# Denominator products in batches of sixteen across head ends, with sixteen exponential buffers

**Profile.** The page is one execution under the profiler, slowest core; times in us unless marked ns, Lnnn a source line. Parts: engine busy times, 40 slices in busy tenths (PEclk is TensorE's granted clock), DMA queues, the critical chain, the costliest instruction groups (busy, mean ns, idle before and its releaser), DMA issues. The chain is left out here.

```text
span 5077.1 us, 67174 instructions; the slowest of 8 cores (5059.4 to 5077.1 us)
## 1 busy us (share of the span) xinstructions
PE 4821.0 (95%) x24864; PEld 2158.7 (43%) x24864; DVE 973.1 (19%) x1953; ACT 1362.9 (27%) x1641; POOL 406.9 (8%) x594
## 2 busy tenths in 40 slices
PE   6999999999999977999999995999899989999998
PEld 2444444444444433444444442444344434443443
DVE  0000000000000015332221110333223222332323
ACT  0000000000000036999999990020002000200011
POOL 2101022211121000000000000000000000000000
PEclk9999999999999999999999997999999999999999
DMA  9735487765577326544433328545854595458444
GB/s 145 113 62 88 83 102 107 102 96 85 85 100 103 55 69 167 140 127 113 110 94 97 89 69 241 188 141 156 277 180 142 156 290 158 145 154 276 145 154 157
DMA packets 355272, 680.82 MB, mean 134 GB/s; under 512 B 55056, under 2 KB 231184, under 8 KB 342544
## 3 DMA queue, kind: packets, MB, share of 16 engines
q0 software_dynamic: 158560, 241.21, 28.9%
q1 hardware_dynamic: 187184, 418.53, 26.2%
q10 hardware_dynamic: 9216, 16.78, 1.1%
HBM read 752.71 MB, written 152.31 MB: 178 GB/s over the span
## 5 line engine op out<-in xcount | busy, mean ns | idle before, releaser
L650 PE MATMUL psd<-wt,act 128*128 128x512 bf16 x8192 | 1806.1, 382 | 121.3 <-DMA wt<-wo_b 95.9
L228 PE MATMUL pa<-x_bf,w_bf 128*128 128x512 bf16 x6144 | 1338.5, 381 | 55.8 <-DMA w_bf<-wk 51.6
L650 PEld LDWEIGHTS psd<-wt,act 128*128 128x128 bf16 x8192 | 804.8, 98 | 1107.8 <-issue 164.4
L465 ACT ACTIVATE pt_sb<-ps_s 128x1024 bf16<-128x1024 f32 (+3 forms) x1280 | 1044.0, 909 | 162.7 <-PE ps_s L420 162.3
L228 PEld LDWEIGHTS pa<-x_bf,w_bf 128*128 128x128 bf16 x6144 | 601.2, 98 | 792.3 <-issue 78.2
L436 PE MATMUL ps_av<-pt_sb,v_sb 128*128 128x512 bf16 (+3 forms) x2560 | 680.8, 348 | 48.4 <-DVE avs L503 48.2
L420 PE MATMUL ps_s<-q_sb,k_sb 128*128 128x512 bf16 (+3 forms) x2560 | 685.5, 350 | 11.4 <-DMA v_sb<-v_scr 9.9
L493 DVE TENSOR_TENSOR pt_sb<-pt_sb,mask_sb 128x256 bf16<-128x256 bf16 x512 | 149.4, 292 | 1846.6 <-ACT pt_sb L465 1846.3
L228 PE MATMUL pa<-w_bf,x_bf 128*128 128x512 bf16 x2048 | 442.2, 379 | 0.0
L826 DVE TENSOR_TENSOR r_sb<-psd,r_sb 128x512 f32<-128x512 f32 x256 | 175.7, 686 | 1076.0 <-PE psd L667 612.1
L436 PEld LDWEIGHTS ps_av<-pt_sb,v_sb 128*128 128x128 bf16 x2560 | 238.3, 98 | 305.1 <-issue 97.2
(11 more groups left out here) (48 smaller groups left out, 906.4 us busy)
## 6 DMA issues: line engine op xcount, KB each, us to landing
wt<-wo_b SPq DMA_DIRECT2D x256, 512.0 KB, 4.2
wt<-wff_b SPq DMA_DIRECT2D x256, 512.0 KB, 3.8
x_bf<-xt_p POOLq DMA_DIRECT2D x64, 512.0 KB, 18.0
wo_b<-wo POOLq DMA_DIRECT2D x128, 256.0 KB, 16.3
w_bf<-wq POOLq DMA_DIRECT2D x128, 256.0 KB, 16.9
wff_b<-wff POOLq DMA_DIRECT2D x128, 256.0 KB, 5.3
rbc<-rec_scr SPq DMA_DIRECT2D x32, 1024.0 KB, 5.0
r_sb<-x_q POOLq DMA_DIRECT2D x16, 2048.0 KB, 31.4
```

Of the source, the lines that this page charges most:

```text
L228: mm = e.matmul(pa[j % 4][:, sub, :], lhsT, rhs, start=(dc == 0), stop=(dc == DC - 1))
L465: e.activation(out=pt_sb[n % NPT][:, :, s:512], in_=ps_s[n % 3][:, :, s:512], func=AF.Exp, scale=ISQ).then_inc(s_exp, 1)
L650: mm = e.matmul(psd[4 * (oc % 2) + ts][:], act[g % 2][:, ts, f, :], wt[w % NWR][:, f % 4, :], start=(f == 0), stop=stop)
```

**Starting point.**

| | us |
|---|---|
| median of 3 runs | 5095.72 |
| lowest, highest | 5090.27, 5697.6 |
| the profiled execution, by its own time | 5079.12 |
| its span in the profile (slowest core) | 5077.1 |

**Computes.**

```python
# x: (4, 4096, 4096) f32; 32 query heads, 8 key/value heads, head size 128
q, k, v = x @ Wq + bq, x @ Wk + bk, x @ Wv + bv
scores = q @ k.T / sqrt(128)                    # causal mask
attn = softmax(scores) @ v                      # exp(scores) @ v / sum(exp(scores))
x = layernorm(x + attn @ Wo + bo)
x = layernorm(x + x @ W.T + bias + low_rank(x))
```

**Modification.** The number of exponential buffers goes from 8 to 16. Denominator products are issued once for eight pairs, sixteen at once. The count runs through the four heads of a group, so that where a head has 4 or 12 pairs (`qt` 0 and 2) a batch takes in pairs of two heads, and every second head ends without a batch. The number of denominator products and their operands stay as they are.

```diff
--- before.py
+++ after.py
@@ -304,7 +304,8 @@
     k_sb = [sb(f"k_sb{i}", [128, 2, 2048], BF16, gb) for i in range(2)]
     v_sb = [sb(f"v_sb{i}", [128, 2, 16, 128], BF16, gb) for i in range(2)]
     q_sb = [sb(f"q_sb{i}", [128, 4, 512], BF16, gb) for i in range(2)]
-    NPT = 8
+    NPT = 16
+    NB = 8
     pt_sb = [sb(f"pt_sb{i}", [128, 2, 512], BF16, gb) for i in range(NPT)]
     avs = [sb(f"avs{i}", [128, 4, 512], F32, gb) for i in range(3)]
     rbc = [sb(f"rbc{i}", [128, 4, 512], F32, gb) for i in range(2)]
@@ -436,24 +437,26 @@
                     mm = e.matmul(ps_av[:, s:512], v_sb[g % 2][:, o, p, :], pt_sb[m % NPT][:, o, s:512],
                                   start=(p == 0 and o == 0), stop=(p == last and o == 1))
                 mm.then_inc(s_av, 1)
-                if p % 4 != 3:
+                t = r * (4 * qt + 4) + p
+                if t % NB != NB - 1:
                     continue
-                if r == 0 and p == 3:
+                if t == NB - 1:
                     if g >= 1:
                         e.wait_ge(s_denc, g)
                     if qt == 0:
                         for j in range(4):
                             e.matmul(ps_den[32 * j:32 * j + 32, :], sel_sb[:, 128:160], q_sb[g % 2][:, 0, :],
                                      start=True, stop=False)
-                for b in range(4):
-                    mb = m - 3 + b
-                    s = s_range(qt, p - 3 + b)
+                for b in range(NB):
+                    mb = m - NB + 1 + b
+                    rb, pb = pairs[mb][2:4]
+                    s = s_range(qt, pb)
                     for o in range(2):
                         j = 2 * (b % 2) + o
-                        mm = e.matmul(ps_den[32 * j:32 * j + 32, s:512], sel_sb[:, 32 * r:32 * r + 32],
+                        mm = e.matmul(ps_den[32 * j:32 * j + 32, s:512], sel_sb[:, 32 * rb:32 * rb + 32],
                                       pt_sb[mb % NPT][:, o, s:512],
-                                      start=(qt > 0 and r == 0 and p == 3 and b < 2),
-                                      stop=(r == 3 and p == last and b >= 2))
+                                      start=(qt > 0 and t == NB - 1 and b < 2),
+                                      stop=(r == 3 and p == last and b >= NB - 2))
                 mm.then_inc(s_den, 1)
 
         def act_attn(e):
@@ -461,7 +464,7 @@
                 s = s_range(qt, p)
                 e.wait_ge(s_s, n + 1)
                 if n >= NPT:
-                    e.wait_ge(s_den, (n - NPT) // 4 + 1)
+                    e.wait_ge(s_den, (n - NPT) // NB + 1)
                 e.activation(out=pt_sb[n % NPT][:, :, s:512], in_=ps_s[n % 3][:, :, s:512],
                              func=AF.Exp, scale=ISQ).then_inc(s_exp, 1)
 
@@ -504,7 +507,7 @@
                 if r == 1 and g >= 1:
                     reciprocal(g - 1)
                 if r == 3:
-                    e.wait_ge(s_den, (m + 1) // 4)
+                    e.wait_ge(s_den, (m + 1) // NB)
                     if g >= 2:
                         e.wait_ge(s_dwr, 64 * (g - 1))
                     e.tensor_copy(out=den_sb[g % 2][:], in_=ps_den[:]).then_inc(s_denc, 1)
```

**Outcome.** Change in run time: -0.45%.

| | before | after |
|---|---|---|
| lowest time, us | 5090.27 | 5064.79 |
| median, us | 5161.15 (7 runs; 5095.72 in the first 3) | 5071.64 (7 runs) |
| ratio after to before, 95% interval | | 0.9955 [0.9943, 0.9967] |
| span of the profiled execution, slowest core, us | 5077.1 | 5062.9 |

The kernel is faster by 0.45%, or 0.0045 x 5095.72 = 23 us. The forecast of 5065 us lies 31 us under the median of 5095.72 that it started from. Some executions of every kernel here have one die at a lower clock and take several per cent longer; the ratios leave them out, which is why a median can stand far from them.

A forecast was written before the change was run, and what follows sets the result against it. TensorE was taken to set the pace in attention from the second query tile on. Terms of 30 + 11 - 9 = 32 us, of which 29 were counted, gave 5065 us, with a range from 5050 to 5086.

The forecast's parts named there:

- The batches: Attention from the second query tile on: entering and leaving the narrow strips costs 0.21 us, paid once for a batch.
- Tiles 1 to 3: Query tiles 1 to 3 of attention: 30 us and 11 us gained, 9 us lost, 32 us in sum.
- 144 batches fewer: Query tiles 1 to 3: 144 of the 160 batches that go, at 0.21 us each, save 30 us.
- waits now hidden at 80 head ends: Head ends: a batch of sixteen hides the 0.13 to 0.15 us wait for the ps_av copy, 11 us.
- the case that larger batches save nothing: Attention: 0.21 us is paid per four products; 32 head ends without a batch in tiles 0 and 2 add about 17 us.
- The new wait in tile 2: Tile 2: at 16 heads ending without a batch the wait grows by about 0.55 us, 9 us in all.
- ScalarE keeps up: Attention: a full exponential takes ScalarE 0.93 us, against about 1.00 us of TensorE for a pair after the change.
- Tile 0: Query tile 0: batches lie within the 48.2 us wait for the ps_av copies, so no effect was expected.
- the order of the work: Tile 0, follow-up rival: sixteen-product batches delay the next head; with added products, 158 us or above; no chance given.

**Why the forecast of 5065 us, a gain of 31 us, came out as 23 us.**

The main cause of the measured 0.9955 [0.9943, 0.9967]: half as many batches of products in the narrow strips of TensorE, each with a fixed cost of about 0.2 us, and hidden waits at head ends, gave 31.6 us in query tiles 1 to 3; and 10.3 us were lost in tile 0, where TensorE, idle for longer at every second head end, fell to the lower of its two clocks (1.2 instead of 2.4 GHz) for 45.1 us instead of 10.5.

**The batches, right.** The forecast took 0.21 us as the price of a batch, paid once whatever its size, from a batch of eight products that cost 0.64 us where their columns would account for 0.43. A batch of sixteen cost 1.08 us, so the eight products added cost 0.44 us and the fixed part is 0.20. That this part is the way into the narrow strips and out of them is an inference; the runs show that it comes once per batch. With sixteen buffers but batches of eight the kernel took 1.0006 [0.9988, 1.0024] of the time before: none of the gain comes from the buffers.

**Tiles 1 to 3, right in size.** Expected were 30 us from 144 batches fewer, 11 us from waits now hidden at 80 head ends, and 9 us lost at 16 head ends of tile 2 that have no batch any more: 32 us. Measured were 9.6, 4.1 and 17.9 us, 31.6 together; the same terms, split by tile, give 11.2, 3.5 and 17.9. With small batches kept in tile 0, tile 1 took 211.5 us, 10.9 less than before, so most of what it lacks came with the batches of tile 0. The forecast then counted 29 of the 32 us, and from a start of about 5094 us; from the median of 5095.72 it is 5067, and the 5111 us that it named for the case that larger batches save nothing is 5113. The new wait in tile 2 shows in the waits of TensorE of the kernel after, from 2224 to 2573 us (total us, times, longest us), as 0.5 us at 16 places:

```profile
PE ps_av L437 <- DVE avs L506: 8.2, 16, 0.5
```

**ScalarE keeps up, right.** TensorE waited for an exponential for 1.5 us in all, once, as before.

**Tile 0, the step that failed.** The forecast put nothing down for tile 0: "batches lie within that wait, and I expect nothing from it." The path was read rightly: a head is paced by the copy out of `ps_av` and what leads to it, and took 4.53 us before and after, with or without a batch. What was left out is the clock of TensorE, which the work inside the wait had kept up. After the change the idle stretch at a head end without a batch grew from 1.66 to 1.92 us, the granted clock of the tile in the slowest core went from 0.96 to 0.83, and heads that met the lower clock took 5.25 to 5.99 us. The eight cores of the kernel after bear it out: where the lower clock lasted for 34.0 us, tile 0 took 153.1 us, and where it lasted for 57.0, it took 162.8. In the mean 34.6 us more at the lower clock cost 10.3 us, 0.30 us each. That it is less than half fits a tile that is in part waiting, which no clock of TensorE changes.

The granted clock of all eight cores shows where it fell. Leave out the first 13 us of the stage, in which TensorE waits for its first data. In the rest of tile 0 the kernel before has 169 idle stretches of about 1.66 us, at which it never fell, and 8 of 1.92 us, one on each core, at which it fell 4 times (5 falls in all). The kernel after has 112 stretches of 1.92 us and 87 falls, 8 to 14 on each core, 82 of them at such a stretch. "At" means during the stretch or within 1.3 us behind it.

For the case that larger batches save nothing the forecast had named 0.55 us lost at each head end without a batch, 16 of them in tile 0, about 9 us. That this is close to the 10.3 us is luck: with the clock up, the heads without a batch took 4.53 us like the others.

The waits themselves did not grow in sum: 40.8 us in tile 0 of core 4 after, at 30 head ends, where the kernel before waited 48.2 us at 31. The time went into products at the lower clock:

```profile
PE ps_av L437 <- DVE avs L506: 40.8, 30, 1.9
...
PE ps_av L437 <- DVE pt_sb L496: 3.6, 1, 3.6
```

(Waits of TensorE of the kernel after, core 4, from 1843 to 2007 us.)

Three runs stand behind this cause. With batches of eight in tile 0 alone the tile took 148.0 us, 11.4 at the lower clock, with 7 falls of the clock on the eight cores. With the batches of sixteen left as they were and eight products more, whose results are not used, at each head end without a batch it took 147.4 us, 8.3 at the lower clock, with one fall, and the kernel 0.9926 [0.9897, 0.9954] of the time before; that leaves nothing for the order of the work. And the kernel before, with 144 of the denominator products of tile 0 left out, got slower there, 152.3 us with 26.5 at the lower clock, against 147.8 with 10.5; it has 106 stretches of 1.77 us, and 37 of its 44 falls stand at them. The time of the whole kernel does not show that loss (0.9994 [0.9979, 1.0008]), only the tile in the trace does.

The Trainium skill, page "TensorE: Matmul & The Clock Gate", section "What's actually happening", says that the array's clock is set by how busy TensorE has been recently, at 1.2 or 2.4 GHz. This case's traces agree: 0.85 us against 0.49 us for two products of 384 columns, behind idle stretches that work moved or left out had lengthened. The same page of the Trainium skill, section "HAM oscillation — how this bites in real kernels", describes a clock that goes down and up again within one loop, there behind waits for DMA of 3 to 5 us. The 45.1 us of tile 0 are spread over its heads in the same way, but here waits of 1.92 us were enough.

**What stays open.** What exactly makes the clock fall was not measured: the kernel before idled for 1.45 to 1.66 us at nearly every head and kept it, the kernel after idled for 1.92 us and for 0.4 to 1.3 us in turn and lost it. Length of a stretch and work between stretches changed together in every run, and not every stretch of 1.92 us brought a fall (82 of 112). How the eight cores come to differ, 34 to 57 us at the lower clock, is open too. The rest of the kernel is left out of the comparison: the projections took 3.5 us more in the trace after and the output stage 2.8 us more, with no code changed, so that one pair of traces gives 15 us less in the mean of the cores where attention alone gives 21.3 and the timed ratio 23. On core 4, the slowest of the kernel after, TensorE also waited once for 3.6 us and once for 2.3 us behind VectorE around the end of tile 0, late, after the clock had fallen many times; no other core shows such a wait in tile 0, and its cause was not looked into.

**What to carry to other kernels.**

A batch of narrow products between full ones has a fixed cost, 0.2 us here, so larger batches pay where TensorE sets the pace. Where TensorE waits in every round, its work inside the wait is not free to be moved: before taking it out, look at the granted clock of that stretch and at the longest waits in it: here the waits of tile 0 shrank in sum, from 48.2 to 40.8 us, while those at every second head grew to 1.92 us, and the clock fell. Here the better mix is large batches in tiles 1 to 3 with small ones in tile 0 (attention 1220.5 us against 1231.2), and it adds no products.

**What the runs showed of the hardware.**

- TensorE's clock fell again and again in tile 0 although the idle stretches between heads stayed under 2 us, but for one of 3.6 us late on core 4: 1.92 us at every second head end in the kernel after, with 45.1 us of 158.1 at the lower level in the mean, against 1.45 to 1.66 us at all head ends but one and 10.5 us before, most of which is the start of the stage.
- More work made the tile shorter, and less made it longer: 128 added products took tile 0 from 158.1 to 147.4 us, and 144 removed ones took it from 147.8 to 152.3 us.
- Eight products of 32 columns of weights and 512 columns of data, in four strips side by side, cost 0.44 us when they follow others of their kind, as much as two full products (0.43 us), and 0.64 us when they stand alone between full ones.
